# Reordered periods, and the last group's experts in batches of four blocks over four PSUM banks

## What was changed

In each period the normalised input (`dve_xn1`) moves ahead of the router's first part on VectorE; ScalarE forms `rqs` in full before it does the Ln and Exp of the router's variance; GpSimd does its router part before slot 1; the logits' matmuls, two small copies and a transpose move. In the prologue the gate projection of group 1 goes to another PSUM bank, with other waits, and in period 0 three of the four sums go ahead of `pe_b` and `pe_dtz`. For group 7 the dummy matmuls before the last sum go from 10 to 4, those before the variance from 3 to 1; the router's variance and logits come before the other variance and X2, which is built on VectorE without the double write; f1, GELU and f2 go in batches of four blocks over four banks, with the GELU output in eight buffers; wb alternates between two banks; and VectorE adds each expert into `acc`, where GpSimd did.

```diff
...
+        LAST = EXP * KC * (G - 1)
+        LAST_F1 = (0, 1, XA, XB)
...
                     pool_x2(eng, prev)
-                    eng.wait_ge(S["xl2"], prev + 1)
+                    pool_router(eng, prev)
                 if i > 0:
                     pool_slot(eng, i, p, 1)
-                if prev is not None:
-                    pool_router(eng, prev)
...
-                a_.activation(sg[:, g % 3, :], P[:, XC, :], ACT.Silu, bias=cols[:, R["b_in"] + 1:R["b_in"] + 2]).then_inc(S["sg"], 1)
+                a_.activation(sg[:, g % 3, :], P[:, (XC, YS)[g], :], ACT.Silu, bias=cols[:, R["b_in"] + 1:R["b_in"] + 2]).then_inc(S["sg"], 1)
...
             act_rq(eng, g)
+            act_rq_exp(eng, g)
             act_rs2(eng, g)
-            act_rq_exp(eng, g)
...
+        def act_gelut(eng, r):
+            eng.wait_ge(S["f1"], LAST + r + 1)
+            if r == 0:
+                eng.wait_ge(S["bm"], SLOTS * G)
+            if r >= 8:
+                eng.wait_ge(S["f2"], LAST + r - 7)
+            a_.activation(ub[:, r % 8, :], P[:, LAST_F1[r % 4], :], ACT.Gelu, bias=b1c[:, r:r + 1]).then_inc(S["gl"], 1)
+
+        def act_wbt(eng, n):
+            eng.wait_ge(S["wb_mm"], EXP * (G - 1) + 2 * n + 2)
+            if n == 0:
+                eng.wait_ge(S["me"], EXP * (G - 1))
+            a_.activation(wbs[:, 2 * n:2 * n + 2, :].rearrange("p e f -> p (e f)"), P[:, (YS, BB)[n % 2], :], ACT.Copy).then_inc(S["wb"], 1)
 
...
-                        if n == 0 and nxt is not None:
+                        if n == 3 and nxt is not None:
                             act_dhi(eng, nxt)
                         if n == 1:
-                            act_wt(eng, prev)
                             if nxt is not None:
                                 act_c(eng, nxt, q, YS)
+                            act_wt(eng, prev)
...
             act_lnF1(eng, G - 1)
-            act_lnF2(eng, G - 1)
+            act_rs2(eng, G - 1)
+            act_rs2_exp(eng, G - 1)
+            eng.wait_ge(S["var2"], G)
+            since(eng, "xn2", 2 * (G - 1))
+            act_rq(eng, G - 1)
+            act_rq_exp(eng, G - 1)
             act_router(eng, G - 1)
             a_.preload_act_table_set("gelu_and_others")
-            for n in range(EXP):
-                act_gelu(eng, G - 1, n)
-                if n == 1:
-                    act_wt(eng, G - 1)
-                if n in range(2, 6):
-                    act_wb(eng, G - 1, n - 2)
+            for r in range(6):
+                act_gelut(eng, r)
+            act_wt(eng, G - 1)
+            act_gelut(eng, 6)
+            act_gelut(eng, 7)
+            for n in range(2):
+                act_wbt(eng, 2 * n)
+                act_wbt(eng, 2 * n + 1)
+                for r in range(4 * n + 8, 4 * n + 12):
+                    act_gelut(eng, r)
...
+        def dve_last(eng, e):
+
+            g = G - 1
+            eng.wait_ge(S["f2"], LAST + KC * (e + 1))
+            if e % 2 == 0:
+                eng.wait_ge(S["wb"], EXP // 2 * g + e // 2 + 1)
+            since(eng, "acc", EXP * g + max(e - 3, 0))
+            at = HW * (e // 2 % 2)
+            v.scalar_tensor_tensor(out=mes[:, e % 4, :], in0=P[:, (XC, XD)[e % 2], at:at + HW],
+                                   scalar=cols[:, R["b2"] + e:R["b2"] + e + 1], in1=wbs[:, e, :],
+                                   op0=ALU.add, op1=ALU.mult).then_inc(S["me"], 1)
+            eng.wait_ge(S["me"], EXP * g + e + 1)
+            if e == 0:
+                eng.wait_ge(S["out_sem"], 32 * g)
+            eng.wait_ge(S["acc"], EXP * g + e)
+            v.tensor_tensor(acc[:, 0, :], t1[:, 2, :] if e == 0 else acc[:, 0, :], mes[:, e % 4, :], ALU.add).then_inc(S["acc"], 1)
...
+                    dve_xn1(eng, prev)
                     dve_router1(eng, prev)
-                    dve_xn1(eng, prev)
                     dve_router2(eng, prev, nxt2)
...
-            dve_xn2(eng, G - 1)
+            dve_router1(eng, G - 1)
+            eng.wait_ge(S["rq"], G)
+            eng.wait_ge(S["xl2"], G - 1)
+            eng.wait_ge(S["f1"], LAST)
+            for h in range(2):
+                q = slice(64 * h, 64 * h + 64)
+                v.tensor_tensor(X2[q, HW * h:HW * h + HW], P[q, XB, 0:HW], rqs[q, :], ALU.mult).then_inc(S["xh2"], 1)
+            v.tensor_tensor(xn, P[:, XB, 0:HW], rqs[:, :], ALU.mult).then_inc(S["xn2"], 2)
+            eng.wait_ge(S["xn2"], 2 * G)
             eng.wait_ge(S["xh2"], 2 * G)
-            v.tensor_tensor(X2[64:128, :], xnt2[0:64, :], X2[0:64, :], ALU.subtract).then_inc(S["xl2"], 1)
-            dve_router1(eng, G - 1)
+            for h in range(2):
+                q, o = slice(64 * h, 64 * h + 64), slice(64 - 64 * h, 128 - 64 * h)
+                low = v.tensor_tensor(X2[o, HW * h:HW * h + HW], xn[q, :], X2[q, HW * h:HW * h + HW], ALU.subtract)
+            low.then_inc(S["xl2"], 1)
             dve_router2(eng, G - 1)
             for e in range(EXP):
-                dve_expert(eng, G - 1, e)
+                dve_last(eng, e)
...
         def pe_projg(eng, g):
-            since(eng, "cs", g)
-            since(eng, "sg", g)
-            for h in range(2):
-                last = pe.matmul(P[:, XC, HW * h:HW * h + HW], Wgs[:, h, :], xnt[:, :], start=True, stop=True)
+            if g == 1:
+                eng.wait_ge(S["aexp"], 3)
+            for h in range(2):
+                last = pe.matmul(P[:, (XC, YS)[g], HW * h:HW * h + HW], Wgs[:, h, :], xnt[:, :], start=True, stop=True)
             last.then_inc(S["g_mm"], 1)
...
+        def pe_f1t(eng, r):
+            e, k = r // KC, r % KC
+            if r == 0:
+                eng.wait_ge(S["xl2"], G)
+                eng.wait_ge(S["scan"], SLOTS * G)
+                eng.wait_ge(S["aexp"], NBLK * G)
+            if r >= 4:
+                eng.wait_ge(S["gl"], LAST + r - 3)
+            bank = LAST_F1[r % 4]
+            pe.matmul(P[:, bank, :], W1H[:, e, 128 * k:128 * k + 128], X2[:, :], start=True, stop=False)
+            pe.matmul(P[:, bank, :], W1L[:, e, 128 * k:128 * k + 128], X2[:, :], start=False, stop=True).then_inc(S["f1"], 1)
+
+        def pe_f2t(eng, r):
+            e, k = r // KC, r % KC
+            eng.wait_ge(S["gl"], LAST + r + 1)
+            if r == 0:
+                eng.wait_ge(S["o2"], G)
+            if r == KC:
+                eng.wait_ge(S["wtc"], G)
+            if e >= 2 and k == 0:
+                eng.wait_ge(S["me"], EXP * (G - 1) + e - 1)
+            at = HW * (e // 2 % 2)
+            for h in range(2):
+                last = pe.matmul(P[64 * h:64 * h + 64, (XC, XD)[e % 2], at:at + HW], W2s[:, e, k, :],
+                                 ub[:, r % 8, HW * h:HW * h + HW], start=(k == 0), stop=(k == KC - 1))
+            last.then_inc(S["f2"], 1)
+
+        def pe_wbt(eng, n):
+            eng.wait_ge(S["wtc"], G)
+            if n >= 2:
+                eng.wait_ge(S["wb"], EXP // 2 * (G - 1) + n - 1)
+            for e in (2 * n, 2 * n + 1):
+                pe.matmul(P[:, (YS, BB)[n % 2], HW * (e % 2):HW * (e % 2) + HW], selW[:, e, :], wT[:, :],
+                          start=True, stop=True).then_inc(S["wb_mm"], 1)
...
                     pe_cenF(eng, prev, q)
+                    pe_router(eng, prev)
                 pe_spread(eng, i, 10)
...
-                    pe_wt(eng, prev)
                     pe_f2(eng, prev, 0)
                     pe_f2(eng, prev, 1)
+                    pe_wt(eng, prev)
...
+                if i == 0:
+                    for k in range(3):
+                        pe_sum(eng, i, k)
                 if nxt is not None:
                     pe_b(eng, nxt)
                 if nxt2 is not None:
                     pe_dtz(eng, nxt2)
-                for k in range(4):
+                for k in range(3 if i == 0 else 0, 4):
                     if k == 3 and nxt is None:
-                        pe_warm(eng, 10, XB)
+                        pe_warm(eng, 4, XB)
                     pe_sum(eng, i, k)
 
             for i in range(G):
@@ -1509,21 +1564,24 @@
             pe_warm(eng, 2)
             pe_cenF(eng, G - 1, 1)
             pe_router(eng, G - 1)
-            pe_warm(eng, 3)
+            pe_warm(eng, 1)
+            pe_vartok(eng, G - 1)
             pe_varF(eng, G - 1)
-            pe_vartok(eng, G - 1)
             pe_warm(eng, 9)
-            pe_pair(eng, G - 1, 0)
-            pe_f1(eng, G - 1, 2)
-            pe_f1(eng, G - 1, 3)
+            for r in range(8):
+                pe_f1t(eng, r)
             pe_wt(eng, G - 1)
-            pe_f2(eng, G - 1, 0)
-            pe_f2(eng, G - 1, 1)
-            for n in range(2, 6):
-                pe_pair(eng, G - 1, n)
-                pe_wb(eng, G - 1, n - 2)
-            for n in range(6, 9):
-                pe_pair(eng, G - 1, n)
+            for r in range(4):
+                pe_f2t(eng, r)
+            for n in range(2):
+                pe_wbt(eng, 2 * n)
+                pe_wbt(eng, 2 * n + 1)
```

(18 more changed lines are left out.)

## The program it belongs to

```python
x = x + conv_ref(_gn(x))              # group norm, 64 -> 64 channel mix, graph layer, mix back: x is (16, 64, 16, 16)
t = _to_tokens(x)                     # (16, 256, 64)
t = t + attn_ref(_ln_t(t))            # a state-space layer, inner width 128, 16 states
t = t + ffn_ref(_ln_t(t))             # 8 experts, top 2 of a softmax
...
def attn_ref(x):
    x_main, x_gate = split(x @ W_in + b_in)
    x_conv = silu(x_main @ W_conv + b_conv)
    B_proj, C_proj = split(x_conv @ W_bc + b_bc)
    dt = softplus(x_conv @ W_dt + b_dt)
    h[t] = exp(dt[t] * A) * h[t-1] + dt[t] * B[t] * x_conv[t]       # a scan over the tokens
    y[t] = sum_state(h[t] * C[t])
    return (y * silu(x_gate)) @ W_out + b_out
def ffn_ref(x):
    logits = x @ Wr + br
    weights, top_idx = top_2_of(softmax(logits)), normalised
    xn = layer_norm(x)                                              # with a gain and a bias for each expert
    y_e = gelu((xn * ln_g[e] + ln_b[e]) @ W1[e] + b1[e]) @ W2[e] + b2[e]    # 64 -> 256 -> 64, all 8 experts
    return sum(weights * y_e over the top 2)
```

## Baseline

| what | us |
|---|---|
| median of three runs (lowest, highest) | 393.88 (392.77, 394.65) |
| the profiled execution's own time | 395.98 |
| its span | 394.3 |
| busy: PE, DVE, ACT, POOL | 329.7, 318.6, 274.0, 274.4 |
| mean granted clock of TensorE | 0.949 |
| group 7's scan ends (last slot times C by DVE, 1.23 us from 355.55) | 356.78 |
| group 7's X2 and its low part: five operations of DVE | 364.63 to 367.13 |
| group 7's experts: first f1 to end of last f2 | 367.18 to 389.06 |
| DVE idle from 100 to 350, three largest causes | 5.7, 1.7, 1.6 |

### Profiler output for the unedited kernel

How to read it: one execution, slowest core, us unless ns; L and a number is a source line. 1 busy time by engine, 2 the same in 40 slices (tenths; PEclk the granted TensorE clock), 3 DMA queues, 4 the chain that set the end, 5 groups by cost and what they waited for, 6 DMA issues and landing times. The chain is left out here.

```text
span 394.3 us, 5585 instructions
## 1 busy us (share of the span) xinstructions
PE 329.7 (84%) x1697; PEld 179.2 (45%) x1697; DVE 318.6 (81%) x416; ACT 274.0 (69%) x465; POOL 274.4 (70%) x276
## 2 busy tenths in 40 slices
PE   0596897668899889988997899789978977999694
PEld 0475354532555255534543454445344625555352
DVE  2777356897899989998998999899989988993411
ACT  1002357688887997899789978987998758661462
POOL 8803505586769977997798879788978894792122
PEclk9996899578999999999999999999999988999898
DMA  7852039999989989958985988599759970000000
GB/s 192 223 112 54 2 92 221 217 215 224 230 197 223 224 207 199 218 122 209 206 185 138 220 193 199 121 215 224 177 134 222 220 167 6 2 2 13 0 2 13
DMA packets 21301, 59.54 MB, mean 151 GB/s; under 512 B 4988, under 2 KB 13336, under 8 KB 15384
## 3 DMA queue, kind: packets, MB, share of 16 engines
q1 hardware_dynamic: 20104, 58.35, 65.0%
q10 hardware_dynamic: 1168, 0.84, 0.9%
HBM read 53.94 MB, written 5.24 MB: 150 GB/s over the span
## 5 line engine op out<-in xcount | busy, mean ns | idle before, releaser
L353 POOL TENSOR_TENSOR hs<-hs,Cs 128x1024 f32<-128x1024 f32 x63 | 149.8, 2378 | 25.9 <-DVE hs L825 24.6
L825 DVE TENSOR_TENSOR_SCAN hs<-av,P 128x1024 f32<-128x1024 f32 x64 | 146.3, 2286 | 4.4 <-PE P L1129 1.3
L688 ACT ACTIVATE hb<-P,b1c 128x512 f32<-128x512 f32 x128 | 81.2, 686 | 14.7 <-PE P L1286 14.4
L819 DVE TENSOR_TENSOR P<-P,ub 128x1024 f32<-128x1024 f32 x62 | 76.0, 1225 | 2.5 <-DMA ub<-u_scratch 1.2
L1300 PE MATMUL P<-hb,W2s 128*64 128x256 f32 x512 | 69.5, 395 | 0.0
L1285 PE MATMUL P<-X,W1H 128*128 128x512 f32 x128 | 56.9, 444 | 6.4 <-ACT hb L688 4.6
L1286 PE MATMUL P<-X,W1L 128*128 128x512 f32 x128 | 51.8, 405 | 0.0
L629 ACT ACTIVATE av<-P,Aneg 128x510 f32<-128x510 f32 x68 | 44.1, 682 | 8.5 <-PE P L1222 4.8
L1300 PEld LDWEIGHTS P<-hb,W2s 128*64 128x64 f32 x512 | 31.6, 137 | 30.9 <-issue 19.9
L1222 PE MATMUL P<-D,selD 128*128 128x512 f32 x64 | 29.8, 511 | 13.4 <-ACT av L629 13.2
L629 ACT ACTIVATE av<-av,Aneg 128x510 f32<-128x510 f32 x60 | 38.3, 708 | 0.4 <-DMA av<-dt_scratch 0.3
(11 more groups left out here) (220 smaller groups left out, 523.8 us busy)
## 6 DMA issues: line engine op xcount, KB each, us to landing
ub<-u_scratch SPq DMA_DIRECT2D x31, 1024.0 KB, 10.8
av<-dt_scratch SPq DMA_DIRECT2D x15, 1024.0 KB, 7.3
dt_scratch<-dts SPq DMA_DIRECT2D x7, 256.0 KB, 2.9
u_scratch<-rl SPq DMA_DIRECT2D x7, 256.0 KB, 2.9
av<-in_L_conv_Wr SPq DMA_DIRECT2D x2, 576.0 KB, 7.0
av<-in_L_conv_Wl SPq DMA_DIRECT2D x2, 576.0 KB, 8.4
res<-in_x SPq DMA_DIRECT2D x4, 256.0 KB, 4.8
hb<-in_L_ffn_W SPq DMA_DIRECT2D x2, 512.0 KB, 6.0
```

The source lines that it names most:

```text
L353: gp.tensor_tensor(hs[:, at, :, :], hs[:, at, :, :], rep(Cs[:, p, :], 1, 2), ALU.mult).then_inc(S["cm"], 1)
L688: a_.activation(hb[:, r % 4, :], P[:, (XA, XB)[r % 2], :], ACT.Gelu, bias=b1c[:, r:r + 1]).then_inc(S["gl"], 1)
L819: v.tensor_tensor(ring, rep(P[:, BB, :], 1, 2), ub[:, 2 * n:2 * n + 2, :], ALU.mult).then_inc(S["bm"], 1)
L825: v.tensor_tensor_scan(hs[:, (SLOTS * g + n) % RING].rearrange("p a t -> p (a t)"), av[:, 2 * n:2 * n + 2, :].rearrange("p a t -> p (a t)" ...
```

## Measured

Run time went down by 2.9%.

| | before | after |
|---|---|---|
| median, us (lowest, highest; 4 runs each) | 393.38 (392.77, 394.65) | 381.35 (380.74, 384.81) |
| ratio, with its 95% interval | | 0.9708 (0.9643 to 0.9774) |
| profiled execution: own time, span | 395.98, 394.3 | 381.92, 380.1 |

The account below looks back on a forecast made before the run. VectorE was taken as the bound in the periods, the last group as a chain through TensorE and its small partners. Savings of 2.5 + 2.0 + 1.4 + 0.7 + 2.7 + 1.1 = 10.4 us gave 384.0 us, range 381.0 to 388.0.

Parts of the forecast that it names:

- The last group's experts: In the last group, four banks keep TensorE going and logits no longer precede the table load: 21.9 to 19.2, saving 2.7 us.
- The periods: On VectorE, the reordered norm fills about 0.4 us of each wait for ScalarE's exponential ahead of the router: 2.5 us.
- The start: In the prologue and period 0, VectorE's waits of 0.87 us (gate projection) and 1.35 us (sums) go: 2.0 us counted.
- The dummy matmuls: Ahead of the last sum, four dummy matmuls instead of ten end in time for its data, saving 1.4 us.
- the end: After the last f2, 2.2 us become about 1.1, as VectorE treats one expert and adds it itself: 1.1 us saved.
- X2: In the last group, X2 starts 0.3 us earlier and takes some 2.1 instead of 2.5 us: 0.7 us saved.
- The way to a slower kernel: Fewer dummies and batched waits leave TensorE at low clock through the last experts: some 13 us more, 396.5 us; chance 0.02.

## Afterwards

### Why the prediction was right in the whole and wrong in its parts

The prediction was 384.0 us (381.0 to 388.0), a gain of about 10 us. Measured were 381.35 us, a gain of 12.0. **The main cause is the experts of the last group, alone at the end with nothing beside them: 5.28 us.** The second is the periods, 4.68 us. Shorter dummy work brought 1.40 and the end 1.22. That the total came out near is partly luck: the experts brought 2.6 us and the periods 2.2 us more than predicted, and the start, with what it set off in period 1, 2.8 us less.

**The last group's experts: right mechanism, half the size.** An expert block is two matmuls "f1", a GELU on ScalarE, then the matmuls "f2". The prediction took the phase from 21.9 us down to 19.2. Measured were 16.60. Two parts of the change work on it, and each was put back by itself. With the blocks in pairs over two banks again it takes 18.64 us, and with the logits again behind the experts' input X2, which delays the GELU table, 18.25. With both missing (the kernel before) it takes 21.88. So putting back one costs 2.04 us, the other 1.65, and both 5.28, which is 1.59 more than the sum. This excess is what the clock costs. In the kernel before TensorE stops for 1.95 us behind two blocks, and its granted clock then falls to a mean of 0.57 from 370.3 to 374.3 us, and to 0.50, the lower level of 1.2 GHz, from 371 to 373. The work behind the stop takes 4.00 us there, and 2.42 at the full clock in the kernel with pairs, 1.58 less. Behind it both kernels take 14.7 us for the rest, so the other edits between them do not bear on this phase. The prediction saw the stop, and of the slow work the eight f2 passes, together 2.8 us. It left out the f1 matmuls ahead of them, which were as slow, and put the batches themselves at nothing, and they are worth 2.04. It also put the matmuls at 17.5 us where an unbroken run takes 16.6. The table load itself is 1.28 us in every trace and was only moved ahead of the first f1. By the Trainium skill (ScalarE: Activation LUTs, "What ACT_TABLE_LOAD costs") a load takes about 1283 ns whatever the set; the traces agree, with 1.28.

**What batching saves where nothing waits.** Four blocks of f1 and f2 with two pairs of wb, the matmuls that spread the router's weights, take 4.39 us in batches (365.52 to 369.91) and 2 x 2.38 = 4.76 in pairs. A second f1 matmul starts 0.23 us after the first, but an f2 behind an f1 after 0.32, and an f1 behind an f2 takes 0.35 us until its second (374.33 to 374.68 in the kernel before). Fewer changes between them mean fewer such gaps. The Trainium skill (TensorE: Matmul & The Clock Gate, "Wait — 56ns, not 53.3ns?") has 215.7 ns from start to start for 512 columns at the full clock; the trace has 0.23 us. The Trainium skill also says (TensorEngine Tiling (Array Packing), "Key Properties") that a change of tiling mode drains the engine; f2 writes 64 rows at a time and f1 128. The trace fits this: from wb to f1, both of 128 rows, the step is 0.12 us, the same as from wb to wb, so there is no gap. No run varies the rows alone.

**The periods: half the size, wrong reason.** The prediction said that the norm's product, moved ahead of the router on VectorE, would fill about 0.4 us of a wait that takes 5.7 us in seven periods, and save 2.5 us in all. The saving from the third scan of period 1 on was 4.68, 0.65 a period in the middle (37.13 against 37.80 us). The place of the product did not bring it. With the old order of the norm and the router put back alone, on VectorE and ScalarE, a period takes 36.85 us, less than the 37.13 of the kernel after. With the logits' matmuls put back alone it takes 37.51. These matmuls now run while TensorE would wait for ScalarE, so the norm's factor `rqs` is ready earlier: in period 4 it is there 3.99 us after VectorE starts `t1s`, the norm's input, where it took 4.72 before and 4.41 with the logits' matmuls back. The wait of 0.90 us ahead of the router vanishes. Once it is gone the product in front has nothing to fill: it delays the logits, and VectorE waits 0.63 us for their exponential where 0.29 would do. With the matmuls late, the new order and the small moves on ScalarE and GpSimd together bring 0.29 us a period (37.51 against 37.80); which of them does was not tested. Part of the gain of the last period, 1.19 us, may be chance: from 320 to 340 us the one profile of the kernel before has a granted clock of 0.79 to 0.86.

**The start: a gain given back.** The prediction took 2.0 us off the prologue and period 0. The gate projection did bring 1.26 us there (9.93 against 11.19 us from the first scan to the third; with that edit alone put back 11.19 again). In five more profiles with the early projection this stretch takes up to 10.50 us, so only 0.7 of the 1.26 are there in all six. The early sums brought nothing: the wait of 1.35 us for them became one of 0.89 for a DMA and of 0.56 for a memset, and with the sums put back alone the stretch takes 23.89 us instead of 23.84. Then 2.09 us are lost at the start of period 1, which the prediction did not see: TensorE's clock is 0.50 from 96 to 100 us, the variance comes late, and VectorE waits 2.08 us for the factor made of it. With the gate projection back the clock there is 1.00 and the stretch takes 14.17 us instead of 15.90 (15.90 to 16.90 in three profiles whose program is the same up to there). So this edit gave back at least what it gained. With the early projection and the old order of norm and router it takes 14.41 at a clock of 0.77; whether the new order has a share in the loss, one profile does not tell.

All six profiled kernels with the early projection have a clock of 0.50 to 0.77 from 96 to 100, both without it have 1.00. That it sets off the low clock is not shown beyond that: the kernel before has a low stretch too, only sooner (0.72 from 92 to 96). TensorE idles 2.25 us ahead of 94.15 in the kernel after, but as long in the one with the projection put back. The kernel after also waits 1.25 us ahead of its last sum, where that one waits 0.30, but with the sums put back TensorE is busy without a break from 88 to 92 and the clock is low all the same. The chain between projection and clock is open.

**The dummy matmuls and the end: right.** 1.4 us were predicted for four dummies instead of ten, and 1.40 measured. The last sum now starts when its data are there. The end was to save 1.1 us and saved 1.22: 1.01 us from the last f2 to the output, with VectorE adding in 0.42 us what took GpSimd about 0.73. With VectorE adding but the experts finished in pairs the end takes 1.87 us, so 0.86 of the 1.22 come from finishing one expert at a time.

**X2: too much.** 0.7 us were predicted and 0.23 measured. The five operations became shorter by 0.28 us (2.50 to 2.22), but `rqs` came no earlier after the start of the last sum (6.41 us, and 6.37 before): the router's variance, now first, takes 0.56 us of matmuls, which uses up what two dummies fewer had freed.

**The way to a slower kernel** was a low clock through all the last experts. The granted clock was 1.00 from 362 to 376 us. The price of 13 us that the prediction gave it does not follow from its own rows: 17.5 us at 1.84 for 0.98 are 15.4 us more.

### What to carry to other kernels

In a tail with nothing beside it, look at what stands ahead of a table load, and give TensorE enough banks to reach past it. With either alone the phase was more than 3 us shorter than with neither and the clock stayed up; with both it was 5.3 us shorter. When a wait on the busiest engine is to be closed, shorten what it waits for and fill it only with what is left over; doing both can put the filler on the path. A gain early in a kernel should be followed over the next few stages before it is counted.

### What was not expected of the hardware

In the kernel before, eight f2 passes took 1.84 us behind a wait of 1.95 us, and 0.98 otherwise. After a wait of 1.03 us in a similar place, in the kernel with the logits put back behind X2, the clock stayed at 1.00 and nothing slowed down. At the start of period 1 the clock differed (0.50 against 1.00) between kernels whose TensorE was idle equally long, 2.25 us, just ahead of it. With the same program in periods 2 to 4 a period repeats within 0.01 us (37.13 three times), so that the scatter of the whole time comes from the set-up, from the start of period 1 and from single low stretches of the clock, as in period 7 of the kernel with the sums put back, where the same stretch takes 38.41 us against 36.08, with a clock of 0.50 from 320 to 325 us.
